# The key tiles in natural order, with the preparation of the normalisation, the butterfly weights and the mid-loop steps in another order

## What was changed

The key tiles are taken in order 0 to 15. The RMS factors of units 0 and 1 are taken by VectorE (add of epsilon) and GpSimd (power -0.5) instead of ScalarE's Ln and Exp, and GpSimd takes the exponential of the scales as a power of e. ScalarE's Exp and Ln of the units alternate; `mean_squares(0)` stands ahead of the amplitudes of units 2 to 4 on TensorE, and the late mean squares stand ahead of the values. GpSimd squares units 2 to 4 first and builds the whole up butterfly before the down one. The steps stand at other slots, three of them are halved, VectorE takes them between its splits, and does the high up stages before, the down steps ahead of, the first queries' sums. Fewer filler matmuls (`keep_warm`) stand at the end, and the bias matmul of the last product is issued earlier.

```diff
-KT_ORDER = (0, 1, 2, 3, 4, 5, 6, 7, 8, 14, 9, 15, 10, 13, 12, 11)
+KT_ORDER = tuple(range(KT))
 V_ORDER = (3, 0, 4, 1, 2)
-SPREAD_AT = ((("spread", 2), 0), (("spread", 3), 1), (("spread", 4), 7))
-
-STEPS = ((("up_lo", 0), 19), (("up_lo", 1), 20), (("up_mid", 0), 21), (("up_mid", 1), 22), (("up_turn",), 28), (("o_turn", 0), 32),
-         (("down_mid",), 34), (("attn_turn", 0), 35), (("wo", 0), 36), (("down_lo",), 37), (("x1_turn", 0), 40))
+STEPS = ((("spread", 2), 0), (("spread", 3), 1), (("spread", 4), 5), (("up_lo", 0), 7), (("up_lo", 1), 8), (("up_mid", 0), 12), (("up_mid", 1), 13),
+         (("up_turn", 0), 24), (("up_turn", 1), 25), (("down_mid", 0), 27), (("down_mid", 1), 28), (("down_lo", 0), 30), (("down_lo", 1), 31), (("o_turn", 0), 34),
+         (("attn_turn", 0), 35), (("wo", 0), 36), (("x1_turn", 0), 39))
...
         def phi_bank(u):
-            return (ps_m[:, 0, :], ps_m[:, 1, :], ps_o[:, 0, :], ps_s[:, 3, :], ps_o[:, 1, :])[u]
+            return (ps_m[:, 0, :], ps_m[:, 1, :], ps_o[:, 0, :], ps_s[:, 0, :], ps_o[:, 1, :])[u]
         def v_bank(u):
             return (ps_m[:, 0, :], ps_m[:, 1, :], ps_o[:, 0, :], ps_s[:, 2, :], ps_m[:, 0, NQ:])[u]
...
             return (ps_s[:, 1, :], ps_o[:, 1, :])[u]
         def mean_bank(u):
-            return ps_s[:, 0, :] if u < 2 else ps_s[:, 3, :]
+            return ps_s[:, min(u, 1), :] if u < 2 else ps_s[:, 3, :]
         def mean_at(u):
-            return STRIP_AT[u] - STRIP_AT[0 if u < 2 else 2]
+            return 0 if u < 2 else STRIP_AT[u] - STRIP_AT[2]
...
-                pe.wait_ge(rms_done, 1 if u < 2 else 2)
+                if u < 2:
+                    pe.wait_ge(rms_powered, u + 1)
+                else:
+                    pe.wait_ge(rms_done, 1)
...
                     if k == "down_mid":
-                        pe.wait_ge(mid_ready, 1)
+                        pe.wait_ge(mid_ready, 2)
                         pe.wait_ge(down_hi_done, 2)
                     else:
-                        taken(("down_mid",))
+                        pe.wait_ge(lo_ready, 2)
+                        taken(("down_mid", s[1]))
                     m = fill(s)
                     wide = mid_wide if k == "down_mid" else lo_wide
-                    for b in range(HB):
-                        ins = by_strips(m[:, b * D:(b + 1) * D], wide[:, 1, b, :], down_feat[:, b, :])
+                    for i in (0, 1):
+                        b = 2 * s[1] + i
+                        ins = by_strips(m[:, i * D:(i + 1) * D], wide[:, 1, b, :], down_feat[:, b, :])
                     full(s, ins)
                 elif k == "up_turn":
                     pe.wait_ge(up_hi_done, 2)
                     m = fill(s)
-                    for b in range(HB):
-                        ins = by_strips(m[:, b * P:(b + 1) * P], up_feat[:, b, 0:D], ident[:, :])
+                    for i in (0, 1):
+                        ins = by_strips(m[:, i * P:(i + 1) * P], up_feat[:, 2 * s[1] + i, 0:D], ident[:, :])
...
-                    m = fill(s) if s[1] == 0 else y_bank(1)
-                    pe.matmul(m[:, 0:D], bias_ones[:, :], out_bias_sb[:, :], start=True, stop=False)
+                    m = y_bank(s[1])
+                    if s[1] == 0:
+                        fill(s)
+                        pe.matmul(m[:, 0:D], bias_ones[:, :], out_bias_sb[:, :], start=True, stop=False)
...
                 if sl.n == 0:
                     pe.wait_ge(edge_ready, 1)
-                    pe.wait_ge(msq_log, 1)
+                    pe.wait_ge(tanh_done, 4)
                     pe.wait_ge(normed, 1)
...
                 if sl.n == 1:
                     values_stand(3)
-                    pe.wait_ge(msq_log, 2)
+                    pe.wait_ge(msq_log, 1)
...
                 step(("y", 0))
-                keep_warm(ps_o[:, 0, :], 10)
+                keep_warm(ps_o[:, 0, :], 5)
+                pe.matmul(y_bank(1)[:, 0:D], bias_ones[:, :], out_bias_sb[:, :], start=True, stop=False)
                 step(("x1_turn", 1))
-                keep_warm(ps_o[:, 0, :], 5)
+                keep_warm(ps_o[:, 0, :], 4)
...
             phases(0)
+            pe.wait_ge(heads_ready, 1)
+            mean_squares(0)
             amplitudes(2)
             amplitudes(3)
             amplitudes(4)
-            pe.wait_ge(heads_ready, 1)
-            pe.wait_ge(amp_sum, 1)
-            mean_squares(0)
             mean_squares(1)
             phases(1)
             pe.wait_ge(strips_ready, 1)
             pe.wait_ge(amp_sum, 2)
+            pe.wait_ge(means_taken, 2)
             spread(spread_bank(0), 0).then_inc(spread_made, 1)
             phases(2)
-            pe.wait_ge(amp_sum, 4)
             phases(3)
             pe.wait_ge(amp_sum, NU)
             phases(4)
+            for u in range(2, NU):
+                mean_squares(u)
+            pe.wait_ge(v_w_loaded, 16)
+            make_values(3)
             pe.wait_ge(flag_ready, 1)
             flag = pe.value_load(shifted[0:1, 0:1])
-            pe.wait_ge(v_w_loaded, 16)
-            make_values(3)
             pe.wait_ge(tanh_done, 1)
             make_values(0)
             make_values(4)
-            pe.wait_ge(tanh_done, 4)
-            for u in range(2, NU):
-                mean_squares(u)
+            pe.wait_ge(tanh_done, 2)
             make_values(1)
+            pe.wait_ge(tanh_done, 3)
+            make_values(2)
             pe.wait_ge(tanh_done, 5)
             spread(spread_bank(1), 1).then_inc(spread_made, 1)
-            make_values(2)
...
-            def rms_of(i):
-                a, b = STRIP_AT[(0, 2)[i]], STRIP_AT[(2, NU)[i]]
-                act.wait_ge(msq_made, (2, NU)[i])
-                act.activation(compact[:, a:b], mean_bank(2 * i)[:, 0:b - a], ACT.Ln, bias=rms_eps[:, 0:1]).then_inc(msq_log, 1)
-                act.wait_ge(msq_log, i + 1)
+            def rms_late():
+                a, b = STRIP_AT[2], STRIP_AT[NU]
+                act.wait_ge(msq_made, NU)
+                act.activation(compact[:, a:b], mean_bank(2)[:, 0:b - a], ACT.Ln, bias=rms_eps[:, 0:1]).then_inc(msq_log, 1)
+                act.wait_ge(msq_log, 1)
                 act.activation(compact[:, a:b], compact[:, a:b], ACT.Exp, scale=-0.5).then_inc(rms_done, 1)
...
             soft_exp(0)
             soft_exp(1)
             soft_log(0)
+            soft_exp(2)
             soft_log(1)
-            soft_exp(2)
+            soft_exp(3)
             soft_log(2)
-            soft_exp(3)
             soft_exp(4)
-            act.wait_ge(scales_split, 1)
-            act.activation(q_scale[:, :], q_scale[:, :], ACT.Exp)
-            act.activation(head_scale[:, :], head_scale[:, :], ACT.Exp).then_inc(q_scale_exp, 1)
+            soft_log(3)
             act.wait_ge(flag_ready, 1)
             flag = act.value_load(shifted[0:1, 0:1])
-            rms_of(0)
-            soft_log(3)
             soft_log(4)
             act.preload_act_table_set(TABLE_SIN_TANH)
             for u in range(NU):
                 tanh(u)
                 sines(u)
             act.preload_act_table_set(TABLE_EXP_LN)
-            rms_of(1)
+            rms_late()
...
-            link(pool.memset(minus_half[:, :], -0.5))
+            pool.memset(powers[:, :], -0.5)
+            link(pool.memset(euler[:, :], math.e))
+            def power_means(u):
+                pool.wait_ge(means_taken, u + 1)
+                c = compact[:, STRIP_AT[u]:STRIP_AT[u + 1]]
+                pool.tensor_tensor(c, c, powers[:, :], ALU.pow).then_inc(rms_powered, 1)
+            power_means(0)
             pool.wait_ge(scale_max, 1)
             link(pool.tensor_scalar(over[:, :], over[:, :], SAFE_LOG_SCALE, None, ALU.is_gt))
             pool.tensor_copy(shifted[:, :], over[:, :]).then_inc(flag_ready, 1)
             pool.tensor_scalar(head_scale[:, :], scale_sb[:, :], over[:, 0:1], None, ALU.mult)
             link(pool.tensor_scalar(under[:, :], over[:, :], 0.0, None, ALU.is_equal))
-            pool.tensor_tensor(q_scale[:, :], q_scale[:, :], under[:, :], ALU.mult).then_inc(scales_split, 1)
+            link(pool.tensor_tensor(q_scale[:, :], q_scale[:, :], under[:, :], ALU.mult))
+            pool.tensor_tensor(head_scale[:, :], euler[:, :], head_scale[:, :], ALU.pow)
+            link(pool.tensor_tensor(q_scale[:, :], euler[:, 0:1], q_scale[:, :], ALU.pow))
+            pool.tensor_scalar(head_scale[:, :], head_scale[:, :], DOWN, None, ALU.mult)
+            pool.tensor_scalar(q_scale[:, :], q_scale[:, :], Q_UP / math.sqrt(HD), None, ALU.mult).then_inc(scales_ready, 1)
+            power_means(1)
             pool.memset(v_ext[:, :, :, HD:VW], 1.0).then_inc(ones_ready, 1)
...
             def widen(f, ready, d):
                 for b in range(HB):
                     ins = f(d, b)
-                if d:
-                    ins.then_inc(ready, 1)
-                else:
-                    link(ins)
-            pool.wait_ge(q_scale_exp, 1)
```

(114 more changed lines are left out.)

## The computation

```python
def split(t): return t.reshape(1, 2048, 16, 8).transpose(0, 2, 1, 3)
q_amp, k_amp = split(softplus(x @ Wq_amp.T)), split(softplus(x @ Wk_amp.T))
q_phi, k_phi = split(pi * tanh(x @ Wq_phi.T)), split(pi * tanh(x @ Wk_phi.T))
q_amp = q_amp / sqrt(mean(q_amp * q_amp, axis=-1, keepdims=True) + 1e-6)   # k_amp the same way
scores = (einsum(q_amp * cos(q_phi), k_amp * cos(k_phi)) + einsum(q_amp * sin(q_phi), k_amp * sin(k_phi))) / sqrt(8)
scores = where(causal, scores * exp(score_log_scale)[None, :, None, None], -inf)
x = layernorm(x + merge(softmax(scores) @ split(x @ Wv.T)) @ Wo.T)
h = butterfly(x @ W_exp + b_exp, up_weights)        # 9 stages of 2x2 blocks on 512 features
h = butterfly(gelu(h + up_bias), down_weights)      # 9 stages
return layernorm(x + h @ W_con + b_con + down_bias)
```

## The kernel as it stood

| | |
|---|---|
| median of 3 runs | 105.74 us (105.47 to 106.0) |
| profiled execution | 106.77 us; span of its slowest core (core 6) 105.2 us |
| spans of cores 0 to 7 | 101.7, 101.4, 102.3, 100.4, 100.0, 101.7, 105.2, 102.2 us |
| mean granted clock of cores 0 to 7 | 0.939, 0.950, 0.954, 0.954, 0.944, 0.937, 0.932, 0.958 |
| busy, core 6 | PE 82.7, PEld 57.5, DVE 60.0, ACT 56.7, POOL 41.7 us |
| granted clock, core 6 | 1.00 but for 24 to 28 us (0.76), 28 to 32 us (0.81), 70 to 80 us (0.66) and the last 5.2 us (0.61) |
| first slot's scores, core 6 | start at 32.79 us; slot 8, the first that needs unit 1's keys, at 42.59 us |
| `ALU.pow` on GpSimd, 128x1 | 4 of them, mean 554 ns |

### One profiled run, no edit

One profiled execution on the slowest core, in us unless ns is written; L12 is line 12 of the kernel. 1 busy time (PEld: TensorE's weight loads), 2 busy tenths in 40 slices (PEclk: granted clock), 3 DMA queues, 4 the chain that ended last, 5 costly groups with the idle time before them and its releaser, 6 DMA issues.

```text
span 105.2 us, 4164 instructions; the slowest of 8 cores (100.0 to 105.2 us)
## 1 busy us (share of the span) xinstructions
PE 82.7 (79%) x1621; PEld 57.5 (55%) x1621; DVE 60.0 (57%) x126; ACT 56.7 (54%) x85; POOL 41.7 (40%) x90
## 2 busy tenths in 40 slices
PE   2799773953999999899989999907999777899700
PEld 2365223642997666565555565506678546577500
DVE  5673955999169999999113793881223312333220
ACT  0414458999933698599945794900526392211300
POOL 4993058988779988879400000000000100020220
PEclk9999999999589999999999999985589999999975
DMA  1989506004430174746441000000000000000101
GB/s 13 235 196 247 181 10 220 7 3 106 102 104 0 22 202 106 207 123 167 118 106 27 6 6 0 6 0 6 0 0 6 6 3 6 0 6 0 33 11 31
DMA packets 7229, 6.91 MB, mean 66 GB/s; under 512 B 1314, under 2 KB 6308, under 8 KB 7204
## 3 DMA queue, kind: packets, MB, share of 16 engines
q1 hardware_dynamic: 6628, 6.32, 22.8%
q10 hardware_dynamic: 576, 0.27, 1.2%
HBM read 2.91 MB, written 0.13 MB: 29 GB/s over the span
## 4 chain that ended last, share of the span: by engine, by line
PE 47%; DVE 17%; issue 12%; DMA 7%; ACT 7%; SPq 3%; POOL 1%; POOLq 1%; DVEq 1%; ACTq 0%
PE ps_o L530 13%; PE ps_m L369 10%; PE ps_s L504 7%; DMA w_sb<-w_in 4%; PE ps_s L362 4%; DMA kq_words<-parts 4%; DVE hi_a L947 3%; DVE hi_b L947 3%; SPq L330 2%; ACT phase L656 2%; PE ps_m L398 2%; ACT phase L662 2%; PE ps_o L394 2%; DVE v_ext L931 2%; PE ps_o L388 1%
## 5 line engine op out<-in xcount | busy, mean ns | idle before, releaser
L687 ACT ACTIVATE prob<-ps_s 128x960 f32<-128x960 f32 (+11 forms) x42 | 34.4, 863 | 21.8 <-PE ps_s L509 21.5
L530 PE MATMUL ps_o<-prob,v_ext 128*9 128x128 f32 (+7 forms) x768 | 24.7, 248 | 1.2 <-issue 1.2
L836 POOL TENSOR_TENSOR rstd<-lnv,minus_half 128x1 f32<-128x1 f32 x4 | 2.2, 554 | 47.8 <-DVE lnv L986 47.8
L504 PE MATMUL ps_s<-kq_words 64*128 64x256 f16 (+15 forms) x256 | 15.3, 227 | 0.8 <-DMA kq_words<-parts 0.6
L530 PEld LDWEIGHTS ps_o<-prob,v_ext 128*9 128x9 f32 x768 | 12.9, 91 | 5.0 <-issue 1.3
L504 PEld LDWEIGHTS ps_s<-kq_words 64*128 64x128 f16 x256 | 6.8, 96 | 9.5 <-issue 9.2
L509 PE MATMUL ps_s<-one_hot,mask_keys 64*128 64x32 bf16 (+5 forms) x84 | 8.0, 186 | 0.7 <-issue 0.7
L362 PE MATMUL ps_s<-xT_sb,w_sb 128*128 128x512 f32 (+1 forms) x12 | 6.8, 700 | 0.7 <-DMA w_sb<-w_in 0.7
L699 ACT ACTIVATE hidT<-ps_s,up_bias_sb 128x128 f32<-128x128 f32 x8 | 2.3, 368 | 8.4 <-PE ps_s L581 4.6
L369 PE MATMUL ps_m<-ident,o_sb 128*32 128x128 f32 x64 | 3.0, 346 | 4.1 <-DVE o_sb L995 4.1
L1066 DVE COPY up_feat<-ps_m 128x258 f32<-128x258 f32 x4 | 1.7, 427 | 6.7 <-PE ps_m L369 6.7
(11 more groups left out here) (150 smaller groups left out, 167.2 us busy)
## 6 DMA issues: line engine op xcount, KB each, us to landing
kq_words<-parts SPq DMA_DIRECT2D x18, 128.0 KB, 2.5
xT_sb<-xT SPq DMA_DIRECT2D x4, 256.0 KB, 6.3
kq_words<-first_parts SPq DMA_DIRECT2D x6, 128.0 KB, 2.7
lo_sb<-lo_coef SPq DMA_DIRECT2D x1, 512.0 KB, 7.5
kq_words<-parts SPq DMA_DIRECT2D x6, 64.0 KB, 2.8
up_feat<-up_x SPq DMA_DIRECT2D x1, 258.0 KB, 3.2
w_sb<-w_in ACTq DMA_DIRECT2D x2, 128.0 KB, 4.9
down_feat<-down_x SPq DMA_DIRECT2D x1, 256.0 KB, 2.8
```

The lines of the kernel that those rows point to most:

```text
L504: pe.matmul(ps_s[:, 2 * s + b, i * w:(i + 1) * w], kq[rows, sl.first + i, keys], kq[rows, sl.first + i, EDGE * kt:NQ], start=(i == 0), sto ...
L530: ins = pe.matmul(ps_o[32 * j:32 * j + VW, t, blk * P + lo - t * P:(blk + 1) * P], v_ext[:, sl.kt, h, :], prob[:, sl.n % NPROB, h % 2, col ...
L687: ins = act.activation(prob[:, sl.n % NPROB, :, 0:n], ps_s[:, 2 * s:2 * s + 2, 0:n], ACT.Exp, scale=DOWN)
```

## Timing with the edit

Run time went up by 43.7%.

The changed kernel took 152.09 us (151.19 to 152.29, 4 runs) beside 105.87 us for the kernel before on the same chip, a ratio of 1.437 with a 95% interval of 1.427 to 1.446. It is 46 us slower. (The medians in this document are over all runs of a kernel; the ratios leave out runs in which some cores were held at a lower clock, so a ratio can differ by a per cent from the quotient of two medians.) All eight cores are slower: their spans are 146.9 to 149.7 us, where before they were 100.0 to 105.2 us. The profiled core after is core 1, with a span of 149.7 us.

A forecast was written before the change was run, and what follows sets the result against it. TensorE was taken to bound the attention loop, held up by VectorE's high butterfly stages. From 105.7 us, 2.5 (loop), 1 (clock), 0.6 (end) and 0.4 (front) were subtracted: 101.2 us, range 98.0 to 106.0.

The forecast's parts named there:

- the wide power: Front, GpSimd: a power of 128x128 takes 1 to 2 us, estimated without a row for that width; 128x1 takes 0.55 us.
- strongest way to slower: Front: power grows with columns to 4 us or more, counts twice; about 107.5 us; chance of slower 0.17.
- the other branch: Front: late squares and wide powers about cancel the gains; 0.4 us earlier likeliest, total 101.2 us; chance of faster 0.78.
- The front without the powers: Front, up to the loop: between 1.5 us earlier and 1 us later, likeliest 0.4 us earlier, with wide powers counted.
- The loop: Attention loop: up steps between VectorE's splits and earlier high up stages save 1.5 to 3 us, 2.5 in the sum.
- one more of clock: Attention loop: perhaps 1 us gained from TensorE's granted clock, which was 0.66 from 70 to 80 us before.
- the 2 us forecast: Attention loop: about 2 us of waiting left at the first down step, slot 27, now with down steps behind it.
- The end: Kernel's tail: five of ten fillers (1.25 us) go and the bias matmul (0.48 us) leaves; 0.6 us saved together.
- The key order: Last key tiles: their natural order moves nothing that could be priced.

## Afterwards

### Why the prediction was wrong

The main cause of the outcome is the length of two GpSimd instructions. The change takes the RMS factors of units 0 and 1 with a power of 128x128 on GpSimd, and each of the two takes 20.8 us. Behind the first stood the flag for which ScalarE waited 21.6 us; TensorE waited 20.0 us for the first power and 22.7 us for the squares behind the second. With a multiply in their place (0.40 us) the changed kernel took 113.89 us instead of 152.09 us: 86% of the slowdown, by the ratios to the kernel before (1.437 and 1.061). With the two powers alone put into the kernel before, that one took 143.20 us against 108.2 us.

**The term that was mis-sized.** The prediction put the wide power at 1 to 2 us, an estimate made without a row for that width, and let it cancel against the work gained at the front. It had one row, 128x1 at 0.55 us, and took most of that for a fixed cost. The traces now give three widths: 0.55 us for 1 column, 2.94 us for 16, 20.8 us for 128. From 1 to 16 columns that is 0.16 us a column, and from 16 to 128 it is again 0.16 us. Nearly all of it grows with the columns, and 0.39 us is fixed. A caution was in reach: with the same one column, another GpSimd instruction of the trace before (the comparison of `over`) took 0.25 us. If the other 0.30 us were the power's own, 128 columns would have made 38 us. The bound should have stood in the sum.

The Trainium skill's page "GPSIMD Engine Reference" (section "Elementwise — side-by-side cycle accounting") gives about 2.6 cycles for each element of a two-input tensor_tensor on GpSimd, beside a measured add. At the 1.2 GHz that the section counts with, an estimate for 128 columns is 0.28 us. The multiply here took 0.40 us with all that is fixed in it, which is of that kind; the power took 20.8 us, 52 times the multiply. So the figure does not carry over to every operation of tensor_tensor.

**The way to a slower kernel was named, as a rival to the forecast.** The prediction's strongest way to slower was that the power's time grows with its columns, counts twice, and holds back GpSimd's squares, TensorE's values and the first scores. That happened, and the forecast went by the other branch. The rival was priced for a power of 4 us, at 107.5 us, and slower was given a 17% chance. (Its 5 us on top of the forecast of 101.2 us would be 106.2 us; where the rest comes from is not said.) With one power made cheap the first scores came 19.1 us sooner, with both 38.6 us sooner.

**The front without the powers** was forecast 1.5 us earlier to 1 us later. With all four powers made cheap the first scores started at 35.57 us, against 32.79 us before, 2.8 us later (the medians of the eight cores differ by the same 2.8 us). So the front would have missed its range with powers that cost nothing. As the trace reads, the mean squares of unit 0 now stand on TensorE ahead of the projection of unit 2, whose exponential starts 3 us later, and all values stand behind GpSimd's squares. TensorE's 2.95 us of idling for ScalarE's tanh, which were to be won, came back as 2.8 us of idling for GpSimd's squares (1.21, 1.02 and 0.59 us).

**The loop** was to give 1.5 to 3 us and one more of clock. It became longer: from the first scores to the last value matmul the median of the eight cores is 55.8 us, 53.3 us before. The clock gave nothing back either: on the profiled cores it averaged 0.94 over the loop before (33 to 86 us) and 0.91 after (78 to 132 us). VectorE's high stages do start earlier: 21.7 us behind the first scores after the change (99.39 less 77.72), 26.0 us before. But the step of the down weights at slot 27 then waited 5.00 us, not the 2 us forecast. Overlooked was that VectorE's flag load and branch moved too. They stood where VectorE had to wait for TensorE anyway (3.73 us idle); now they stand between the high stages of the up butterfly and those of the down butterfly, and VectorE stands still for 3.01 us behind the branch. With the powers cheap and that branch left out, the wait for down_feat was 4.2 us instead of 6.35 us, the loop was 2.1 us shorter, and the kernel took 108.17 us, ratio 1.019. The 4.2 us that remain are more than the 2 us forecast: the down step came too early for VectorE's chain even so. A page of the Trainium skill, "Runtime: NRT & Kernel Launch" (section "Instruction fetch mechanics"), says that a taken branch whose target is outside the window of instructions already loaded has to wait for a fetch. The trace agrees as far as it goes: the gap follows the branch at once, waits for no semaphore, and goes away with the branch. That the fetch itself is the 3 us was only argued.

**The end** was to be 0.6 us shorter by fewer fillers and an earlier bias matmul. (The rows it named add up to 1.1 us, 0.62 for five of the ten fillers and 0.48 for the bias matmul; the smaller figure came without a reason.) From VectorE's last copy of `attnT` to the last normalised row it took 10.2 us before and 9.5 us after on all eight cores, 0.7 us less, so this term came out about as forecast. It did not show in the time from the last value matmul on (13.8 us before, 13.7 us after), since the stretch ahead of the copy became 0.6 us longer, with a gap of 0.72 us on TensorE whose cause is open. **The key order** was given no price: alone it made 107.19 us of 107.43 us, within the scatter.

What stays open is the last 2% or so by which the changed order, with cheap powers and no branch, is still behind. By the medians of the eight cores its first scores start 2.6 us later and its loop is 2.0 us longer than before, but no run moved only one of them back.

### What to carry to other kernels

Before an operation is moved to another engine at a new width, its time per column has to be known; one row at one column cannot tell a fixed cost from a rate, and the sum must carry the bound in which all of it grows with the columns. On an engine that runs in order, ask next what stands behind the moved instruction: here one flag copied behind the first power held ScalarE for 21.6 us. A branch is a piece of work as well; leave it where its engine waits anyway. And read a stage on all cores: the two slowest cores alone hid that the loop had become 2.5 us longer.

### What the runs showed of the hardware

- GpSimd's power of float32 took 0.55, 2.94 and 20.8 us for 1, 16 and 128 columns on 128 partitions, 0.16 us a column. A multiply of 128 columns took 0.40 us.
- VectorE stood still for 2.87 and 3.01 us, in two traces, after a branch over a body that was not run; in the run without the branch the gap was gone.
- TensorE's granted clock was 0.56 and 0.57 of full speed over two windows of 46 us together in which it worked 5.4 us, 0.69 from 66 to 78 us, where it worked 11.1 us, and 1.00 from 78 to 100 us, where it was busy throughout.
